# Local transformer stage: scores in one block ahead of the first mixture, fourth rotation ahead of the maxima, gate and value pairs early in their step

## The chip, the core and the metric

The kernel runs on one core of a Trainium2 chip. The metric is the device time of one execution in microseconds (us); lower is better. PE is the engine for matrix products, with PEld its weight loads; DVE, ACT and POOL are the vector, scalar and GpSimd engines, SP issues the transfers.

## What is computed

The reference is a chain of layers over 4,096 tokens of 128 channels (16 sequences of 256). The change touches one stage of it, a local transformer of six layers, each an attention over windows of 32 tokens and a gated feed-forward:

```python
q = l2norm(q) * qs;  k = l2norm(k) * ksc          # 16 heads of 64
q = q * cos * scale + rotate_half(q) * sin * scale
k = k * cos * inv + rotate_half(k) * sin * inv
sim = einsum('bhwie,bhwje->bhwij', bq, bk2) * 8   # a window against itself and the one before
attn = softmax(where(mask, -max, sim), -1)
x = x + (attn @ v) @ Wo
hg = layernorm(shift_tokens(x)) @ W1 + b1;  a, gate = split(hg, 2)
x = x + a * gelu(gate) @ W2 + b2
```

## The kernel before

Everything is float32. A layer is cut into 32 tiles of 128 tokens, so the stage has 192 tiles, and one **step** of the loop starts one tile. A tile passes through five steps: in step n the engines project tile n (`project`, four units of 512 columns: two for q, two for k), transpose q and k of tile n-2 (`turn_qk`) and compute its scores (`scores`), transpose the probabilities of tile n-3 (`turn_probs`) and mix its inputs with them (`mix`, two pieces), and multiply tile n-4 with the product of value and output weights (`project_out`, four parts). Four tiles make a group for the feed-forward. `group_at(n, lag)` says in which steps a group has work: the row statistics at lag 9, the transposed rows at lag 11, gate and value (`hidden`, three chunks, in each a gate matmul of 512 columns and a value matmul) at lag 12, the second product (`project_hidden`) at lag 13. So the steps come in four kinds: n mod 4 = 0 has `hidden`, 1 has `project_hidden`, 2 has neither, 3 has the transposed rows; odd steps also transpose the next input (`turn_x` on PE, `copy_x` on ACT). There are 48 groups, 45 of them in steps that still project.

Each engine works through its own queue in the order of the Python code; semaphores join the queues. Nothing reorders them. What ACT does for PE in a step: `square` of each projected unit, `copy_turned` of each transposed bank, the exponentials (`exps`), `copy_mixed` after each mixture, `gelu`. DVE: `rotate` of each unit (two products with the tables, then the sum of squares), `shift_scores` (two maxima, two subtractions), in the next step `sum_probs`, then `gate_hidden`, which multiplies value and gelu. POOL adds and normalises the rotated units and the probabilities.

Three sets of PSUM banks tie them together. All transposes share one bank (`turn_bank`); the two score banks are read by `shift_scores`; and projections, gates, values and `project_hidden` alternate over two ring banks, the next use of a bank waiting for its reader two entries earlier. That order is written out in `add_ring`, with the semaphore that each entry frees.

The lines the text speaks of: L1123 the projection, L1131 the transposes of q and k, L1142 and L1150 the mask and the 64 small score matmuls (each shown as two in the trace), L1159 the transposed probabilities, L1174 the mixture, L1186 `project_out`, L1215 the transposed rows, L1224 gate and value, L1113 `turn_x`; on ACT L1307 `square`, L1336 `exps`, L1344 `copy_mixed`, L1299 and L1300 `copy_x`, L1376 the table load after the last gelu; on DVE L1508 and L1512 the two products of `rotate`.

Of the kernel before, what the change touches and what calls it, by code (L numbers as in the profile page):

```python
# [23 lines left out]
TPB = SEQ // P  # L24
# [861 lines left out]
def local_transformer_stage(core):  # L886
# [8 lines left out]
    Q, K = 0, 1  # L895
    core.x_in_memory = dram["L0_attn_x"].rearrange("b (t p) c -> p (b t) c", p=P)
    with ExitStack() as ctx:
# [114 lines left out]
        with nc.Block() as block:  # L1012
# [93 lines left out]
            def _(pe):  # L1106
# [28 lines left out]
                def scores(i):  # L1135
                    b, t = i // TPB, i % TPB
                    pe.wait_ge(sem["copied"], copied_at["k", i, 1])
# [7 lines left out]
                    for j in range(PAIRS):  # L1145
# [7 lines left out]
                    last.then_inc(sem["scored"], 1)  # L1153
# [85 lines left out]
                for n in range(LAST_STEP):  # L1239
                    now = lambda lag: 0 <= n - lag < TILES  # L1240
                    if now(0):
                        project(n, 0)
                    if now(2):
                        turn_qk(n - 2, "q", 0)
                    if now(0):
                        project(n, 1)
                    if now(2):
                        turn_qk(n - 2, "q", 1)
                    if now(4):
                        project_out(n - 4, 0)  # L1250
                    if now(2):
                        turn_qk(n - 2, "k", 0)
                    if now(4):
                        project_out(n - 4, 1)
                    if now(2):
                        turn_qk(n - 2, "k", 1)
                    if now(0):
                        project(n, 2)
                    if now(3):
                        turn_probs(n - 3, 0)  # L1260
                    if now(2):
                        scores(n - 2)
                    if now(0):
                        project(n, 3)
# [19 lines left out]
                    if group_at(n, 12) is not None:  # L1284
                        hidden(group_at(n, 12), 1)
                    if starts(n, 3) is not None:
                        multiply_weights(n // NT)
                    if group_at(n, 12) is not None:
                        hidden(group_at(n, 12), 2)
# [4 lines left out]
            def _(act):  # L1294
# [73 lines left out]
                def gelu(q, c):  # L1368
                    n, k = INS[c], CH * q + c
                    act.wait_ge(sem["gate_done"], k + 1)  # L1370
# [10 lines left out]
                for n in range(LAST_STEP):  # L1381
                    now = lambda lag: 0 <= n - lag < TILES
                    if now(0):
                        square(n, 0)
# [4 lines left out]
                    if now(0):  # L1389
                        square(n, 1)  # L1390
                    if now(2):
                        copy_turned("q", n - 2, 1)
                        copy_turned("k", n - 2, 0)
                        copy_turned("k", n - 2, 1)
                    if now(0):
                        square(n, 2)
                    if now(3):
                        copy_turned("p", n - 3, 0)
                    if now(0):
                        square(n, 3)  # L1400
# [5 lines left out]
                    if group_at(n, 12) is not None:  # L1406
                        nc.scalar.preload_act_table_set("gelu_and_others")
# [9 lines left out]
                    if group_at(n, 12) is not None:  # L1417
# [3 lines left out]
                    if group_at(n, 12) is not None:  # L1421
                        gelu(group_at(n, 12), 1)
                    if starts(n, 3) is not None:
                        copy_products(n // NT)
                    if group_at(n, 12) is not None:
                        gelu(group_at(n, 12), 2)
# [69 lines left out]
            def _(dve):  # L1496
# [95 lines left out]
                for n in range(LAST_STEP):  # L1592
# [7 lines left out]
                    if now(0):  # L1600
                        rotate(n, 0)
                        rotate(n, 1)
# [8 lines left out]
                    if group_at(n, 12) is not None:  # L1611
                        gate_hidden(group_at(n, 12))
# [1363 lines left out]
```

## Time and profile before

| what | value |
|---|---|
| median of 3 runs | 5454.93 us (5452.17 to 5469.91) |
| profiled execution | 5467.54 us, its span 5465.7 us |
| PE busy | 4689.4 us, 86% of the span |
| DVE, ACT, POOL busy | 68%, 52%, 51% |
| granted clock of PE, mean | 0.935 |
| the stage | first projection at 219.7 us, last at 3551 us |

The shares are means over all stages. What the change can do is decided in the stage between 220 and 3,600 us, where the projections of the 192 tiles stand.

### The profile page before, as it was taken

How to read it: one execution, taken by the hardware profiler on the slowest of the kernel's cores; microseconds unless marked ns; L12 is line 12 of the kernel's file. 1: busy time of each engine (PE TensorE's matmuls, PEld its weight loads, DVE VectorE, ACT ScalarE, POOL GpSimd, SP SyncE). 2: the span in 40 equal slices, each digit the busy share in tenths (PEclk: the TensorE clock that was granted, in tenths of full speed). 3: DMA queues.
4: the chain of work that ended last, by engine and by line, in shares of the span. 5: the costliest groups of instructions: out<-in, count | busy, mean ns of one | idle time of the engine just before them, and what ended most of it. 6: DMA issues, size and time to landing. Idle time of an engine off the chain costs nothing. (4 is left out here: it accounts for less than half of the span.)

```text
span 5465.7 us, 143416 instructions
## 1 busy us (share of the span) xinstructions
PE 4689.4 (86%) x57103; PEld 3331.9 (61%) x57103; DVE 3691.6 (68%) x8589; ACT 2815.7 (52%) x6208; POOL 2812.9 (51%) x3349
## 2 busy tenths in 40 slices
PE   7699999999999999999999999956284999945896
PEld 3366666666666666666666666644263666623665
DVE  7777777777777777777777777747724656667443
ACT  2266666666666666666665665631023666641342
POOL 4476676767667677766776676711022333311000
PEclk9899999999999999999999999977587999967898
DMA  0211111111111111111111110000211000000002
GB/s 21 71 29 25 25 34 37 25 25 34 29 28 25 33 33 29 25 34 32 28 23 35 25 27 21 17 21 6 68 52 31 2 2 1 1 24 13 26 28 58
DMA packets 312164, 150.62 MB, mean 28 GB/s; under 512 B 146143, under 2 KB 301003, under 8 KB 311243
## 3 DMA queue, kind: packets, MB, share of 16 engines
q1 hardware_dynamic: 309451, 137.20, 10.4%
q8 instruction: 461, 7.55, 0.6%
q0 software_dynamic: 2048, 4.20, 0.3%
q14 instruction: 204, 1.67, 0.1%
HBM read 101.10 MB, written 27.41 MB: 24 GB/s over the span
## 5 line engine op out<-in xcount | busy, mean ns | idle before, releaser
L1436 POOL TENSOR_TENSOR loc_a<-loc_a,loc_b 128x512 f32<-128x512 f32 x768 | 977.7, 1276 | 236.3 <-DVE loc_b L1512 235.6
L1123 PE MATMUL psum<-loc_wqk,loc_xt 128*128 128x512 f32 x1536 | 828.5, 622 | 15.1 <-issue 4.6
L1186 PE MATMUL psum<-loc_m,xn_rows 128*128 128x128 f32 x6144 | 825.2, 278 | 5.0 <-DVE y_rows L1544 3.1
L1307 ACT ACTIVATE loc_sq<-psum 128x512 f32<-128x512 f32 x768 | 455.4, 593 | 685.2 <-PE psum L1123 684.6
L1461 POOL TENSOR_TENSOR loc_a<-loc_a,loc_rn 128x512 f32<-128x512 f32 x768 | 786.0, 1046 | 0.1
L1186 PEld LDWEIGHTS psum<-loc_m,xn_rows 128*128 128x128 f32 x6144 | 755.4, 193 | 47.5 <-issue 44.7
L1508 DVE TENSOR_TENSOR loc_a<-psum,loc_rope 128x512 f32<-128x512 f32 x768 | 523.4, 681 | 336.0 <-ACT loc_sq L1307 323.6
L1468 POOL TENSOR_TENSOR xn_cols<-xn_cols,loc_rec 128x512 f32<-128x512 f32 x384 | 394.0, 1047 | 665.3 <-DVE loc_rec L1539 664.9
L1512 DVE TENSOR_TENSOR loc_b<-psum,loc_rope 128x512 f32<-128x512 f32 x768 | 520.6, 678 | 0.0
L1344 ACT COPY xn_rows<-psum 128x512 f32<-128x512 f32 x768 | 411.9, 588 | 204.0 <-PE psum L1174 200.8
L1516 DVE TENSOR_REDUCE loc_n<-loc_sq 128x8 f32<-128x512 f32 x768 | 516.8, 673 | 0.0
L1131 PEld LDWEIGHTS psum<-ident,loc_a 128*128 128x128 f32 x3072 | 339.4, 141 | 275.2 <-issue 262.2
L1131 PE MATMUL psum<-ident,loc_a 128*128 128x128 f32 x3072 | 478.4, 279 | 13.9 <-ACT loc_qt L1325 7.9
L1174 PE MATMUL psum<-xn_cols,loc_x 64*128 64x256 f32 x3072 | 436.7, 402 | 22.8 <-ACT xn_rows L1344 21.9
L769 POOL TENSOR_TENSOR l2a_p<-l2a_p,l2a_rec 128x256 f32<-128x256 f32 (+1 forms) x256 | 211.7, 827 | 439.3 <-DVE l2a_rec L756 439.3
L1325 ACT COPY loc_kt<-psum 128x512 f32<-128x512 f32 x384 | 225.1, 586 | 314.3 <-PE psum L1131 314.3
L1150 PE MATMUL psum<-loc_kt,loc_qt 64*32 64x64 f32 x24576 | 293.8, 225 | 79.7 <-issue 79.6
L1150 PEld LDWEIGHTS psum<-loc_kt,loc_qt 64*32 64x32 f32 x24576 | 281.4, 105 | 94.2 <-issue 83.9
L1174 PEld LDWEIGHTS psum<-xn_cols,loc_x 64*128 64x128 f32 x3072 | 272.9, 186 | 89.0 <-issue 48.5
L1159 PEld LDWEIGHTS psum<-ident,xn_cols 128*128 128x128 f32 x1536 | 178.4, 142 | 238.8 <-issue 238.6
L1523 DVE TENSOR_REDUCE loc_top<-psum 128x8 f32<-128x512 f32 x384 | 245.6, 680 | 82.7 <-PE psum L1150 82.7
L1123 PEld LDWEIGHTS psum<-loc_wqk,loc_xt 128*128 128x128 f32 x1536 | 232.6, 191 | 109.2 <-issue 50.8
(370 smaller groups left out, 8551.6 us busy)
## 6 DMA issues: line engine op xcount, KB each, us to landing
loc_x<-loc_shifted SPq DMA_DIRECT2D x192, 256.0 KB, 4.0
loc_shifted<-y_rows SPq DMA_DIRECT2D x144, 64.0 KB
loc_wqk<-in_L_ffn_Wqkv SPq DMA_DIRECT2D x24, 256.0 KB, 3.8
x_rows<-y_rows SPq DMA_DIRECT2D x96, 64.0 KB
x_rows<-y_rows SPq DMA_DIRECT2D x96, 63.5 KB
moe_w<-in_L_ffn_W SPq DMA_DIRECT2D x16, 256.0 KB, 4.7
l3a_qk<-l3a_rot SPq DMA_DIRECT2D x16, 256.0 KB, 2.1
grp_w<-in_L_ffn_W SPq DMA_DIRECT2D x16, 256.0 KB, 4.1
```

The source lines that it names most:

```text
L1123: nc.tensor.matmul(ring("p", i, unit), xt[:, b % 2, t * P:(t + 1) * P], wqk[:, unit * 512:(unit + 1) * 512], start=True, stop=True).then_i ...
L1131: last = nc.tensor.transpose(turn_bank[:, j * P:(j + 1) * P], a[:, (UNITS * i + unit) % (3 * UNITS), j * P:(j + 1) * P], core.ident[:, :])
L1150: last = nc.tensor.matmul(score_bank[h][32 * w:32 * w + 32, 64 * j:64 * j + 64], qt[rows_h, i % 2, j, 32 * w:32 * w + 32], kt[rows_h, b % ...
L1174: last = nc.tensor.matmul(u_bank[h][:, 256 * v:256 * v + 256], x2[rows_h, b % 3, WPT * t + w, :], pt[rows_h, i % 2, :, 32 * w:32 * w + 32] ...
L1186: last = nc.tensor.matmul(y_bank[:, 0:P], u[:, i % 2, h // 2, h % 2, :], m[:, h, :], start=(h == 0), stop=(h == HEADS - 1))
L1307: nc.scalar.activation(sq[:, g % 2, :], ring("p", i, unit), ACT.Square).then_inc(sem["squared"], 1)
L1344: nc.scalar.copy(to, u_bank[h].rearrange("p (w j q) -> p w j q", w=2, j=PAIRS)).then_inc(sem["u_copied"], 1)
L1436: nc.gpsimd.tensor_tensor(part, part, b_[:, g % 2, :], ALU.add).then_inc(sem["added"], 1)
L1461: nc.gpsimd.tensor_tensor(part, part, rn[:, i % 2, 8 * unit:8 * unit + 8].rearrange("p (h e) -> p h e", e=1).to_broadcast([P, 8, DH]), ALU ...
L1508: nc.vector.tensor_tensor(a[:, g % (3 * UNITS), :].rearrange("p (h d) -> p h d", d=DH), src.rearrange("p (h d) -> p h d", d=DH), cos, ALU. ...
L1512: nc.vector.tensor_tensor(b_[:, g % 2, :].rearrange("p (h s d) -> p h s d", s=2, d=32), halves, sin, ALU.mult).then_inc(sem["rotated"], 1)
L1516: nc.vector.tensor_reduce(n2[:, i % 2, 8 * unit:8 * unit + 8], sq[:, g % 2, :].rearrange("p (h d) -> p h d", d=DH), AX.X, ALU.add).then_in ...
```

## The change

On PE the scores, which stood between the two transposes of the probabilities, now stand after the second of them and after part 2 of `project_out`, directly ahead of the first mixture. Their mask matmuls are a function of their own, `mask_scores`. The three chunks of `hidden` move from the end of their step to between the q and k transposes, and so ahead of the two k projections; the ring entries move with them. On ACT the exponentials go behind `copy_mixed` 0 and `copy_x`, and the gelus and their table loads follow the early chunks. On DVE the fourth rotation goes ahead of `shift_scores`, which comes last in the projections' part of the step, and `gate_hidden` follows the second rotation. The transfers and POOL's queue keep their order.

```diff
@@ add_ring
             if n < TILES:
-                for unit in range(UNITS):
+                for unit in (Q0, Q1):
+                    add_ring(("p", n, unit), "rotated", UNITS * n + unit + 1)
+            if group_at(n, 12) is not None:
+                for c in range(CH):
+                    add_ring(("gate", group_at(n, 12), c), "gelu_done", CH * group_at(n, 12) + c + 1)
+                    add_ring(("value", group_at(n, 12), c), "h_ready", CH * group_at(n, 12) + c + 1)
+            if n < TILES:
+                for unit in (K0, K1):
                     add_ring(("p", n, unit), "rotated", UNITS * n + unit + 1)
...
-            if group_at(n, 12) is not None:
-                for c in range(CH):
-                    add_ring(("gate", group_at(n, 12), c), "gelu_done", CH * group_at(n, 12) + c + 1)
-                    add_ring(("value", group_at(n, 12), c), "h_ready", CH * group_at(n, 12) + c + 1)
@@ PE
-                def scores(i):
-                    b, t = i // TPB, i % TPB
-                    pe.wait_ge(sem["copied"], copied_at["k", i, 1])
+                def mask_scores(i):
+                    t = i % TPB
                     if i >= 1:
                         pe.wait_ge(sem["shifted"], 2 * i)
...
+                def scores(i, pairs):
+                    b, t = i // TPB, i % TPB
+                    if pairs.start == 0:
+                        pe.wait_ge(sem["copied"], copied_at["k", i, 1])
+                    for j in pairs:
...
                     if now(4):
                         project_out(n - 4, 0)
+                    if group_at(n, 12) is not None:
+                        hidden(group_at(n, 12), 0)
...
                         turn_probs(n - 3, 0)
-                    if now(2):
-                        scores(n - 2)
...
+                    if now(2):
+                        mask_scores(n - 2)
+                        scores(n - 2, range(0, 8))
                     if now(3):
                         mix(n - 3, 0)
-                    if group_at(n, 12) is not None:
-                        hidden(group_at(n, 12), 0)
@@ ACT
                         copy_turned("p", n - 3, 1)
-                    if now(2):
-                        exps(n - 2, 0)
-                        exps(n - 2, 1)
...
                         copy_x((n + 1) // 2)
-                    if group_at(n, 12) is not None:
-                        gelu(group_at(n, 12), 0)
+                    if now(2):
+                        exps(n - 2, 0)
+                        exps(n - 2, 1)
                     if now(3):
                         copy_mixed(n - 3, 1)
@@ DVE
+                    if group_at(n, 12) is not None:
+                        gate_hidden(group_at(n, 12))
                     if group_at(n, 9) is not None:
                         measure_rows(group_at(n, 9))
                     if now(0):
-                        rotate(n, 2)
+                        rotate(n, K0)
+                        rotate(n, K1)
                     if now(2):
                         shift_scores(n - 2)
-                    if now(0):
-                        rotate(n, 3)
-                    if group_at(n, 12) is not None:
-                        gate_hidden(group_at(n, 12))
```

The instructions of PE in a step with `hidden`, from the first transpose of the probabilities (`xn_cols`) on, before (`loc_w` are the feed-forward's weights, `loc_m` those of `project_out`):

```order
L1159 MATMUL psum<-ident,xn_cols 128x128 x4
L1142 MATMUL psum<-loc_window_mask,loc_pick 32x512 x8
L1150 MATMUL psum<-loc_kt,loc_qt 32x64 x64
L1123 MATMUL psum<-loc_wqk,loc_xt 128x512
L1159 MATMUL psum<-ident,xn_cols 128x128 x4
L1186 MATMUL psum<-loc_m,xn_rows 128x128 x4
L1174 MATMUL psum<-xn_cols,loc_x 128x256 x4
L1224 MATMUL psum<-x_rows,loc_w 128x512 x2
L1186 MATMUL psum<-loc_m,xn_rows 128x128 x4
L1174 MATMUL psum<-xn_cols,loc_x 128x256 x4
```

The same place of the changed kernel:

```order
L1168 MATMUL psum<-ident,xn_cols 128x128 x4
L1127 MATMUL psum<-loc_wqk,loc_xt 128x512
L1168 MATMUL psum<-ident,xn_cols 128x128 x4
L1195 MATMUL psum<-loc_m,xn_rows 128x128 x4
L1145 MATMUL psum<-loc_window_mask,loc_pick 32x512 x8
L1158 MATMUL psum<-loc_kt,loc_qt 32x64 x64
L1183 MATMUL psum<-xn_cols,loc_x 128x256 x4
L1195 MATMUL psum<-loc_m,xn_rows 128x128 x4
L1183 MATMUL psum<-xn_cols,loc_x 128x256 x4
```

The scores have gone behind the last projection, the second transpose and part 2 of `project_out`; the gate and value matmuls are gone from between the mixtures. They now stand earlier in that step, from the second q projection on:

```order
L1127 MATMUL psum<-loc_wqk,loc_xt 128x512
L1135 MATMUL psum<-ident,loc_a 128x128 x4
L1195 MATMUL psum<-loc_m,xn_rows 128x128 x4
L1233 MATMUL psum<-x_rows,loc_w 128x512 x2
L1135 MATMUL psum<-ident,loc_a 128x128 x4
L1195 MATMUL psum<-loc_m,xn_rows 128x128 x4
L1233 MATMUL psum<-x_rows,loc_w 128x512 x2
```

Each pair (gate, value) has one transpose and one part of `project_out` between it and the next. On ACT, from the last copy of transposed probabilities of a step with transposed rows to the first square of the next step, before:

```order
L1325 COPY xn_cols<-psum 128x512
L1336 ACTIVATE xn_cols<-xn_cols 128x8x64 x2
L1365 ACTIVATE x_rows<-psum,loc_shift,loc_gain 128x512
L1344 COPY xn_rows<-psum 128x2x8x32 x2
L1299 COPY loc_xt<-psum 64x256
L1300 COPY loc_xt<-psum 64x255
L1344 COPY xn_rows<-psum 128x2x8x32 x2
L1307 ACTIVATE loc_sq<-psum 128x512
```

And now:

```order
L1335 COPY xn_cols<-psum 128x512
L1375 ACTIVATE x_rows<-psum,loc_shift,loc_gain 128x512
L1354 COPY xn_rows<-psum 128x2x8x32 x2
L1309 COPY loc_xt<-psum 64x256
L1310 COPY loc_xt<-psum 64x255
L1346 ACTIVATE xn_cols<-xn_cols 128x8x64 x2
L1354 COPY xn_rows<-psum 128x2x8x32 x2
L1317 ACTIVATE loc_sq<-psum 128x512
```

The two exponentials have gone from ahead of the first pair of mixture copies to behind the input copies, directly ahead of the second pair.

## Rows read from the trace of the kernel before

**Rows 1.** The page: busy time, share of the span and instructions.

```profile
PE 4689.4 (86%) x57103; PEld 3331.9 (61%) x57103; DVE 3691.6 (68%) x8589; ACT 2815.7 (52%) x6208; POOL 2812.9 (51%) x3349
```

**Rows 2.** Windows of 1,000 us inside the stage, with granted clock and DMA share.

```profile
2000.00:3000.00 1000.00, 963.85 (x13008) 682.69 (x13007) 749.40 (x1391) 616.43 (x1184) 705.46 (x865) 1.00 0.13 30
```

**Rows 3.** The waits of PE, 300 to 3550 us: total, times, longest (us).

```profile
PE psum L1150 <- issue: 76.5, 53, 2.1
PE psum L1174 <- ACT xn_rows L1344: 19.5, 76, 0.5
...
PE psum L1113 <- ACT x_rows L1365: 6.5, 26, 0.3
```

**Rows 4.** The timeline of PE, 2008 to 2030: start, us, operation, count.

```profile
2008.09 0.63 PE L1159 MATMUL psum<-ident,xn_cols 128*128 128x128 f32 x4
...
2008.87 1.46 PE L1150 MATMUL psum<-loc_kt,loc_qt 64*32 64x64 f32 x128
2010.26 1.13 PE L1123 MATMUL psum<-loc_wqk,loc_xt 128*128 128x512 f32 x2
2011.22 0.60 PE L1159 MATMUL psum<-ident,xn_cols 128*128 128x128 f32 x4
2011.66 1.06 PE L1186 MATMUL psum<-loc_m,xn_rows 128*128 128x128 f32 x8
2012.64 0.63 PE L1215 MATMUL psum<-ident,loc_rows 128*128 128x128 f32 x4
2013.20 1.14 PE L1174 MATMUL psum<-xn_cols,loc_x 64*128 64x256 f32 x8
...
2016.89 1.12 PE L1123 MATMUL psum<-loc_wqk,loc_xt 128*128 128x512 f32 x2
...
2019.73 1.06 PE L1186 MATMUL psum<-loc_m,xn_rows 128*128 128x128 f32 x8
...
2029.08 1.98 PE L1224 MATMUL psum<-x_rows,loc_w 128*128 128x512 f32 x4
```

**Rows 5.** The timeline of PE, end of the step that starts at 2054.56.

```profile
2065.57 1.14 PE L1174 MATMUL psum<-xn_cols,loc_x 64*128 64x256 f32 x8
...
2067.97 1.14 PE L1174 MATMUL psum<-xn_cols,loc_x 64*128 64x256 f32 x8 [0.18 <-ACT xn_rows L1344]
```

**Rows 6.** The timeline of ACT, 2012 to 2037.

```profile
2012.56 1.23 ACT L1336 ACTIVATE xn_cols<-xn_cols 128x512 f32<-128x512 f32 x2
...
2014.38 1.07 ACT L1344 COPY xn_rows<-psum 128x512 f32<-128x512 f32 x2
2015.34 0.37 ACT L1299 COPY loc_xt<-psum 64x256 f32<-64x256 f32 x1
2015.73 0.37 ACT L1300 COPY loc_xt<-psum 64x255 f32<-64x255 f32 x1
...
2018.05 0.60 ACT L1307 ACTIVATE loc_sq<-psum 128x512 f32<-128x512 f32 x1
...
2036.68 1.28 ACT L1376 ACT_TABLE_LOAD   x1
```

**Rows 7.** The timeline of DVE, 2018 to 2022.

```profile
2018.68 0.69 DVE L1508 TENSOR_TENSOR loc_a<-psum,loc_rope 128x512 f32<-128x512 f32 x1 [2.09 <-ACT loc_sq L1307]
...
2021.08 0.68 DVE L1512 TENSOR_TENSOR loc_b<-psum,loc_rope 128x512 f32<-128x512 f32 x1
```

**Rows 8.** The timeline of all engines, 2143 to 2148.

```profile
2143.11 0.63 PE L1159 MATMUL psum<-ident,xn_cols 128*128 128x128 f32 x4
...
2143.89 1.32 PE L1150 MATMUL psum<-loc_kt,loc_qt 64*32 64x64 f32 x113
...
2146.85 0.34 PE L1150 MATMUL psum<-loc_kt,loc_qt 64*32 64x64 f32 x15 [1.64 <-issue]
```

**Rows 9.** Transfers in 2144 to 2147: busy tenths in 40 slices, queue.

```profile
DMA  0009000000000000000000000000000000000000
...
q8 instruction: 1, 0.02, 2.7%
```

More of the change, by code:

```diff
@@ L895, in local_transformer_stage @@
     Q, K = 0, 1
+    Q0, Q1, K0, K1 = range(UNITS)
     core.x_in_memory = dram["L0_attn_x"].rearrange("b (t p) c -> p (b t) c", p=P)
@@ L1144, in scores @@
                                              skip_group_check=True)
-                    for j in range(PAIRS):
+                def scores(i, pairs):
[3 more added lines that the diff above has]
+                    for j in pairs:
                         for w in range(WPT):
@@ L1152, in scores @@
                                                         start=False, stop=True, skip_group_check=True)
-                    last.then_inc(sem["scored"], 1)
+                    if pairs.stop == PAIRS:
+                        last.then_inc(sem["scored"], 1)
                 def turn_probs(i, half):
@@ L1241, in _ @@
                     if now(0):
-                        project(n, 0)
+                        project(n, Q0)
                     if now(2):
@@ L1254, in _ @@
                         project_out(n - 4, 1)
+                    if group_at(n, 12) is not None:
+                        hidden(group_at(n, 12), 1)
                     if now(2):
                         turn_qk(n - 2, "k", 1)
+                    if group_at(n, 12) is not None:
+                        hidden(group_at(n, 12), 2)
                     if now(0):
-                        project(n, 2)
+                        project(n, K0)
                     if now(3):
                         turn_probs(n - 3, 0)
-                    if now(2):
-                        scores(n - 2)
                     if now(0):
-                        project(n, 3)
+                        project(n, K1)
                     if now(3):
@@ L1369, in gelu @@
                     n, k = INS[c], CH * q + c
+                    if c == 0:
+                        nc.scalar.preload_act_table_set("gelu_and_others")
                     act.wait_ge(sem["gate_done"], k + 1)
@@ L1383, in _ @@
                     if now(0):
-                        square(n, 0)
+                        square(n, Q0)
                     if now(2):
@@ L1389, in _ @@
                     if now(0):
-                        square(n, 1)
+                        square(n, Q1)
                     if now(2):
                         copy_turned("q", n - 2, 1)
+                    if group_at(n, 12) is not None:
+                        gelu(group_at(n, 12), 0)
+                    if now(2):
                         copy_turned("k", n - 2, 0)
+                    if group_at(n, 12) is not None:
+                        gelu(group_at(n, 12), 1)
+                    if now(2):
                         copy_turned("k", n - 2, 1)
+                    if group_at(n, 12) is not None:
+                        gelu(group_at(n, 12), 2)
                     if now(0):
-                        square(n, 2)
+                        square(n, K0)
                     if now(3):
@@ L1399, in _ @@
                     if now(0):
-                        square(n, 3)
+                        square(n, K1)
                     if now(3):
                         copy_turned("p", n - 3, 1)
-                    if now(2):
-                        exps(n - 2, 0)
-                        exps(n - 2, 1)
-                    if group_at(n, 12) is not None:
-                        nc.scalar.preload_act_table_set("gelu_and_others")
                     if group_at(n, 11) is not None:
@@ L1416, in _ @@
                         copy_x((n + 1) // 2)
-                    if group_at(n, 12) is not None:
-                        gelu(group_at(n, 12), 0)
+                    if now(2):
+                        exps(n - 2, 0)
+                        exps(n - 2, 1)
                     if now(3):
                         copy_mixed(n - 3, 1)
-                    if group_at(n, 12) is not None:
-                        gelu(group_at(n, 12), 1)
                     if starts(n, 3) is not None:
                         copy_products(n // NT)
-                    if group_at(n, 12) is not None:
-                        gelu(group_at(n, 12), 2)
             @block.gpsimd
@@ L1600, in _ @@
                     if now(0):
-                        rotate(n, 0)
-                        rotate(n, 1)
+                        rotate(n, Q0)
+                        rotate(n, Q1)
+                    if group_at(n, 12) is not None:
+                        gate_hidden(group_at(n, 12))
                     if group_at(n, 9) is not None:
```

5 lines of the change are left out of this document (1 added, 4 removed).

## The prediction

> **What bounds the kernel now.** I read the page first. PE is busy for 86% of the span, DVE for 68%, ACT and POOL for about half [rows 1]. These are means over stages, so I took the windows of the stage next. Between 2,000 and 3,000 us PE is busy for 964 of 1,000 us at a granted clock of 1.00, which is the 2.4 GHz level, and DVE for 749 [rows 2]. The reader should see that PE is the bound here and that nearly nothing is left to win from waits: about 4% of some 3,330 us.
>
> The waits of PE say what that rest is [rows 3]. The largest is no wait for an engine: 53 times, 76.5 us in all, PE stops ahead of a score matmul and the releaser is "issue". The mixtures wait 19.5 us for ACT's copies, and the input transpose 6.5 us for the copy of the transposed rows. The order in which PE's matmuls stand is otherwise free of waits. So the change, which only reorders, can gain from these three and from the gaps between kinds of matmul, and it can lose by putting something on PE too near to what it needs.
>
> **The long stop inside the scores.** Scores are 128 matmuls and as many weight loads in 1.46 us (2008.87), against 8 matmuls in 1.06 us for a part of `project_out` [rows 4]. In the step at 2143 the first 113 run through, and the last 15 start at 2146.85, after 1.64 us of idleness [rows 8]. Within 2144 to 2147 exactly one transfer started, in the fourth slice of 75 ns, so near 2144.25, and it is of the instruction queue [rows 9]. It precedes the restart by 2.6 us. I read it as a piece of PE's program that came late: scores use up instructions far faster than anything else here, and the piece after them was asked for 1.1 us after the transpose at 2143.11 began, which is the last matmul ahead of the scores that must wait for another engine (it needs the bank that ACT has just copied). If PE's queue is released at such a wait and then runs freely, the time from that transpose to the end of the scores is what covers the transfer. That release is my inference from one stop and not a row.
>
> **The steps of the change.**
>
> *Scores behind `project_out` 2.* The last waiting matmul ahead of the scores becomes the second transpose of the probabilities, and part 2 of `project_out`, which waits for nothing, stands between. It takes 0.98 us (2011.66 to 2012.64) [rows 4]. By my reading a stop of 1.44 us (76.5 / 53) shrinks to about 0.46. This does not hold in steps with transposed rows, a quarter of all, because the row transposes also wait and come last, as close to the scores as before. Three quarters of 76.5 us is 57; a third of it remains, 18, and I add 4 for stops that now begin a little earlier in the program. The term is **-35 us**. Its bounds are 0, if the transfer is asked for elsewhere, and -76.5, if all stops go.
>
> The page "Runtime: NRT & Kernel Launch" of the Trainium skill, section Instruction fetch mechanics, says that an engine's program is refilled in 16 KiB blocks and that crossing into a new block is mostly hidden. Rows 8 show a block of about that size (0.02 MB) that is not hidden. By that rule the order would not matter and this term would be 0.
>
> *Switches of shape.* A transpose followed by a matmul of its own shape takes 0.44 us to the next start (2011.22 to 2011.66), followed by the mixture (64 rows high) 0.56 (2012.64 to 2013.20) [rows 4]. So entering another shape costs about 0.12. Before, a step changes shape into the scores, out of them, into and out of each mixture: six times. Now scores and first mixture touch, five times. What scores to mixture costs is not in the trace; if it is as dear as leaving the scores was, one change of 0.12 is saved; if touching kinds that both differ cost double, nothing is. I take half, 0.06 in 190 steps, **-11 us**, bounds -23 and +23.
>
> The page "TensorEngine Tiling (Array Packing)" of the Trainium skill, section Key Properties, says that a change of tiling mode drains the engine. The 0.12 us agrees in sign, and by the rule this term would be one drain less, -23.
>
> *Mixture to mixture.* The second mixture needs the copy of the first. In a step with neither rows nor `hidden` it starts 2.40 us after the first (2065.57 to 2067.97) with a wait of 0.18 [rows 5]. Its own work in between is 1.07 and 0.98, so 2.05, and the wait costs 0.35 in starts. In the steps with `hidden` a gate and value pair of 1.98 us stood between and hid this. It is moved away, so these steps now pay 0.35 too: 45 times, **+16 us**. In the other direction, with `exps` behind `copy_mixed` 0 and the row copy no longer queued behind `exps`, the waits for late copies go: the 6.5 us of `turn_x`, and of the 19.5 us of the mixtures all but the 0.18 in 48 plain steps, 11 us. Together **-17 us** [rows 3, 5].
>
> *`exps` behind `copy_x`.* This is where I expect a new wait. Take a step with transposed rows, first mixture at 0. ACT starts its copy at 1.18 (2014.38 less 2013.20), the input copy 0.96 later (2015.34) and is done with its two parts at 2.90; the exponentials take 1.15 to the next start; so `copy_mixed` 1 starts at 4.05, and the square of the next step 1.04 later, 5.09 (before, 2018.05 less 2013.20 is 4.85, but with the mixtures 2.63 apart) [rows 4, 6]. The next step starts at 2.40 + 1.06 = 3.46. So the first square comes 1.63 after its start instead of 1.16, and rotation follows 0.63 later (2018.05 to 2018.68) at 2.26. DVE has ended `sum_probs` and the store by then, at about 1.8, so the later maxima cost nothing more. The second rotation's products end 3.07 after the first's start (2018.68 to 2021.08 and 0.68 more) [rows 7], at 5.33.
>
> *Gate and value early.* Nearly all hidden steps follow such a step. The first value matmul takes the ring bank that the second rotation reads. PE reaches `project_out` 0 at 2.84 (2019.73 less 2016.89), the gate 0.95 later (a part of `project_out` takes 0.98 to the next start), and the value 0.93 after that (the four matmuls of a gate and value pair last 1.98), at 4.72 [rows 4]. It waits until 5.33 and 0.05 more: 0.63 us, 45 times, **+28 us**. Bounds: if squares were not late, 0.2 us, +9; if the chain slips by the 1.28 us of a table load [rows 6] as well, 1.9 us, +86. What is queued behind the value: the k transposes, and so the rest of the step. The later pairs have a transpose and a part of `project_out` between them, 1.4 us, which covers the gelu of 0.7 and DVE's product of 0.75; I find no wait. The first table load runs while PE is at the value; the second ends about 0.1 us after the k projection it delays, **+3 us**.
>
> *Fourth rotation ahead of the maxima.* In the plain steps DVE ends the fourth rotation about when the scores end, and next needs its result a step later. The cover is DVE's idle quarter (68% busy); I cost it at nothing. Were the cover gone, maxima that start 0.5 late in 190 steps would still pass 1.9 us of slack before the k projection.
>
> **Sum.** -35 - 11 + 16 - 17 + 28 + 3 = -16 us on the profiled execution of 5467.5, so 5451. That execution lies 12.6 us above the median of the runs shown, so the forecast is **5439 us**.
>
> **The rivals.**
>
> *The stop inside the scores stays as it is* (0 in place of -35). For it: the release at a waiting matmul is inferred. Against: the 1.1 us between that transpose and the request. Time: 5439 + 35 = 5474, 0.35% slower.
>
> *The early gates chain up.* One mechanism on the other side: the ring in a hidden step runs q0, q1, gate, value, and each value waits for a reader on DVE, whose queue holds the second rotation first. If the wait at the first value is not 0.6 but 1.9 us, since the chain of exponentials, squares and rotations slips, the step gets 1.3 us longer, 45 times +58: 5497, 0.8% slower. It decides from a wait of 1.0 us on. For it: there are six links. Against: each has its row.
>
> *The stops vanish* (-76 in place of -35): the output projection covers them wholly, rows steps too: 5398, 1.0% faster. Against: in rows steps nothing is different.
>
> *Nothing measurable happens*: gains and losses cancel, near 5455. That is the upper part of my likeliest case.
>
> **How the numbers follow.** This kernel's measurement can tell about 0.3%, 16 us. My forecast's mechanisms together: 0.50, with a range of its own from 5420 to 5460. The unchanged stop 0.22, the chained gates 0.16, the vanished stops 0.12. Faster by over 0.3%: half and a little of the first, and all of the last, 0.42. Within 0.3%: the rest of the first and part of the second, 0.32. Slower 0.26. The range that leaves out 2 in 10 is 5398 to 5492.
>
> **What would show each step.** In the changed profile the waits of PE should show: the issue wait ahead of a score matmul near 40 us, most of its members under 1 us, the long ones in steps with transposed rows; the wait of the gate or value line for DVE's `rotate` product near 25 us, 45 times; no wait of `turn_x` for the row copy; mixtures 2.40 apart in every kind of step. The square that opens a hidden step should start 1.6 us after it. The prediction is wrong if the issue wait is unchanged, if the value waits over 1 us, or if a wait of a k projection for gelu or DVE shows up.

## The result and the profile after

| | before | after |
|---|---|---|
| median | 5455.42 us (7 runs, 5451.96 to 5469.91) | 5440.65 us (7 runs, 5434.99 to 5445.98) |
| profiled execution, its span | 5467.54, 5465.7 us | 5434.99, 5433.2 us |
| masks of the first tile to masks of the last | 3337.4 us | 3310.0 us |

The ratio of after to before is 0.9961, with a 95% interval from 0.9951 to 0.9972. That is 0.4% faster, against the 5439 us forecast. The profiled executions lie 32.5 us apart, 27.4 of them between the first and the last masks.

The page, busy time of each engine, answers to [rows 1]:

```profile
PE 4672.1 (86%) x57069; PEld 3322.5 (61%) x57103; DVE 3743.8 (69%) x8589; ACT 2824.6 (52%) x6208; POOL 2803.4 (52%) x3349
```

The window of 1,000 us, as in [rows 2]: PE is still the bound, and still at a granted clock of 1.00.

```profile
2000.00:3000.00 1000.00, 965.31 (x13018) 682.27 (x13017) 766.07 (x1391) 624.23 (x1191) 699.96 (x860) 1.00 0.13 29
```

The waits of PE, 300 to 3550 us, as in [rows 3]:

```profile
PE psum L1158 <- issue: 52.9, 61, 2.0
PE psum L1135 <- ACT loc_qt L1335: 17.0, 39, 1.2
PE psum L1183 <- ACT xn_rows L1354: 16.6, 92, 0.5
...
PE psum L1233 <- DVE loc_b L1524: 6.9, 42, 0.2
```

Here the reader is to see four things. The stops inside the scores fell from 76.5 to 52.9 us in all; they happen more often (61 times for 53) and are shorter. The wait of the input transpose for the row copy has gone. The first value matmul (L1233) waits in 42 of 45 hidden steps, as forecast, but 0.16 us by this view and not 0.63 (in starts it is 0.43 late, see below). And there is a wait that nobody forecast: a q transpose (L1135) for ACT's copy of the one before it.

The timeline of PE over the scores of a step with rows, and the start of the hidden step behind it:

```profile
2201.89 0.63 PE L1224 MATMUL psum<-ident,loc_rows 128*128 128x128 f32 x4
2202.45 0.41 PE L1145 MATMUL psum<-loc_window_mask,loc_pick 64*32 64x512 bf16 x8
2202.67 1.34 PE L1158 MATMUL psum<-loc_kt,loc_qt 64*32 64x64 f32 x115
2205.29 0.34 PE L1158 MATMUL psum<-loc_kt,loc_qt 64*32 64x64 f32 x13 [1.28 <-issue]
2205.56 1.13 PE L1183 MATMUL psum<-xn_cols,loc_x 64*128 64x256 f32 x8
...
2207.96 1.13 PE L1183 MATMUL psum<-xn_cols,loc_x 64*128 64x256 f32 x8
2209.02 1.13 PE L1127 MATMUL psum<-loc_wqk,loc_xt 128*128 128x512 f32 x2
2209.98 0.60 PE L1135 MATMUL psum<-ident,loc_a 128*128 128x128 f32 x4
2210.42 1.02 PE L1127 MATMUL psum<-loc_wqk,loc_xt 128*128 128x512 f32 x2
2211.86 0.63 PE L1135 MATMUL psum<-ident,loc_a 128*128 128x128 f32 x4 [0.41 <-ACT loc_qt L1335]
```

The transfers in 2202 to 2206, as in [rows 9]: one, in the tenth slice of 0.1 us, near 2202.9.

```profile
DMA  0000000007000000000000000000000000000000
...
q8 instruction: 1, 0.02, 1.8%
```

It starts 1.0 us after the row transpose at 2201.89 began and 2.4 us ahead of the restart, as the 1.1 and 2.6 us of before [rows 8, 9]. This is not one case: each of the 52 stops before and 61 after (300 to 3520 us) has an instruction transfer ahead of it. It starts 1.12 us (the middle value) after the last transpose ahead of the scores before and 1.03 after, and 2.4 us ahead of the restart in both. The timeline of ACT in the same place tells why the q transpose waits:

```profile
2206.74 1.07 ACT L1354 COPY xn_rows<-psum 128x512 f32<-128x512 f32 x2 [3.41 <-PE psum L1183]
...
2208.48 1.15 ACT L1346 ACTIVATE xn_cols<-xn_cols 128x512 f32<-128x512 f32 x2
2209.66 1.07 ACT L1354 COPY xn_rows<-psum 128x512 f32<-128x512 f32 x2
2210.61 0.62 ACT L1317 ACTIVATE loc_sq<-psum 128x512 f32<-128x512 f32 x1
2211.10 0.61 ACT L1335 COPY loc_qt<-psum 128x512 f32<-128x512 f32 x1
```

The square starts 1.59 us into the hidden step (2209.02 to 2210.61; 1.63 was forecast). The copy of turned q stands behind it and ends at 2211.7, and the second transpose uses the bank that it empties.

The length of a step, from its first projection to the next step's, over the timeline of PE from 300 to 3520 us (mean us, 40 to 45 steps a kind): hidden 20.38 before and 20.80 after, `project_hidden` 18.21 and 17.68, plain 15.00 and 14.65, with rows 16.05 and 15.79. So the hidden steps lost 0.42 and the others gained 0.53, 0.35 and 0.26.

### The profile page after: what moved, and what is told of

Its sections match the earlier page's. It is cut to its first block and busy times, and to the rows that moved or that the text cites. A ratio compares the mean times of both kernels' runs of the same rounds, so it can differ in the third digit from the quotient of the medians.

```text
span 5433.2 us, 143191 instructions
## 1 busy us (share of the span) xinstructions
PE 4672.1 (86%) x57069; PEld 3322.5 (61%) x57103; DVE 3743.8 (69%) x8589; ACT 2824.6 (52%) x6208; POOL 2803.4 (52%) x3349
## 5 line engine op out<-in xcount | busy, mean ns | idle before, releaser
L1127 PE MATMUL psum<-loc_wqk,loc_xt 128*128 128x512 f32 x1536 | 814.6, 613 | 10.7 <-ACT loc_m L1366 4.6
L1135 PEld LDWEIGHTS psum<-ident,loc_a 128*128 128x128 f32 x3072 | 347.0, 141 | 332.4 <-issue 322.0
L1135 PE MATMUL psum<-ident,loc_a 128*128 128x128 f32 x3072 | 476.3, 278 | 24.8 <-ACT loc_qt L1335 23.1
L1168 PEld LDWEIGHTS psum<-ident,xn_cols 128*128 128x128 f32 x1536 | 165.3, 141 | 271.0 <-issue 270.9
L1183 PEld LDWEIGHTS psum<-xn_cols,loc_x 64*128 64x128 f32 x3072 | 279.9, 186 | 81.1 <-issue 53.5
```

The source lines that it names most:

```text
L1127: nc.tensor.matmul(ring("p", i, unit), xt[:, b % 2, t * P:(t + 1) * P], wqk[:, unit * 512:(unit + 1) * 512], start=True, stop=True).then_i ...
L1135: last = nc.tensor.transpose(turn_bank[:, j * P:(j + 1) * P], a[:, (UNITS * i + unit) % (3 * UNITS), j * P:(j + 1) * P], core.ident[:, :])
L1183: last = nc.tensor.matmul(u_bank[h][:, 256 * v:256 * v + 256], x2[rows_h, b % 3, WPT * t + w, :], pt[rows_h, i % 2, :, 32 * w:32 * w + 32] ...
```

## The experiments

Each ratio is against the kernel before in the same batch of runs: a median of 5461.55 us beside `near`, `rotate_back`, `exps_first` and `shift128`, 5459.65 beside `hidden_only`, `hidden_back` and the two of heads, 5471.65 beside the other four. So compare ratios, not medians. A difference to the changed kernel is the difference of two such ratios, each with an interval of its own, and is good to about 10 us. Waits are those of PE from 300 to 3550 us unless another window is named.

**1. Scores without `project_out` 2 ahead of them.**

```diff
 turn_probs(n - 3, 1)
+mask_scores(n - 2)
+scores(n - 2, range(0, 8))
 project_out(n - 4, 2)
...
-mask_scores(n - 2)
-scores(n - 2, range(0, 8))
```

> The changed kernel with the scores directly behind the second transpose of the probabilities, ahead of part 2 of project_out. Only the 0.98 us of that part between the last waiting matmul and the scores is taken away. Theory (a piece of PE's program is asked for when that waiting matmul is released, and what lies between covers its transfer): the idle time ahead of score matmuls goes from 52.9 us back to about 80, each stop in steps without row transposes is longer by about 0.9 us (1.4 to 1.7 instead of 0.5 to 1.2), and in steps with row transposes, where part 2 and the rows now follow the scores, nothing gets shorter. Time +25 to +30 us over the changed kernel, about 5468. Rival (the stops do not depend on what stands ahead): idle time 50 to 55 us, time within 8 us of 5441.

Measured: 5525.29 us, 1.0114 (1.0098 to 1.0131), some 83 us over the changed kernel by the ratios. The stops came as the theory had them (80.9 us for about 80; the middle stop in steps without rows is 1.39 us), but the time is much dearer than either theory. Its waits:

```profile
PE psum L1158 <- issue: 80.9, 58, 2.0
...
PE psum L1195 <- issue: 9.4, 12, 1.3
```

and its timeline of PE in a step with neither rows nor `hidden`:

```profile
2005.73 0.63 PE L1168 MATMUL psum<-ident,xn_cols 128*128 128x128 f32 x4
2006.29 0.41 PE L1145 MATMUL psum<-loc_window_mask,loc_pick 64*32 64x512 bf16 x8
2006.52 1.46 PE L1158 MATMUL psum<-loc_kt,loc_qt 64*32 64x64 f32 x128
2007.90 1.16 PE L1195 MATMUL psum<-loc_m,xn_rows 128*128 128x128 f32 x8
2008.99 1.13 PE L1183 MATMUL psum<-xn_cols,loc_x 64*128 64x256 f32 x8
```

The stops grow by 37 us (90.3 with those that now fall into `project_out`, against 53.5). The rest is shape, in starts: transpose to masks 0.56 and `project_out` to mixture 1.09, where the changed kernel has transpose to `project_out` 0.46 and `project_out` to masks 0.99. That is 0.20 in each of some 145 steps and 0.14 in those with rows, 35 us. Together 72, and the profiled spans differ by 75.7. So both the cover of `project_out` and the scores' place beside the mixture carry the gain. The transfers of its 57 stops still start 1.00 us (middle value) behind that second transpose, which now stands directly ahead of the masks: they moved with the transpose and not with the scores.

**2. Fourth rotation behind the maxima again.**

```diff
 rotate(n, K0)
-rotate(n, K1)
 shift_scores(n - 2)
+rotate(n, K1)
```

> The changed kernel with the fourth rotation behind the maxima and subtractions again. The prediction costed this move at nothing. Theory: DVE gets through the maxima at the same time, but the row sums of the next step and with them its first rotation come behind 1.8 us of rotation, so the first value matmul of a hidden step waits about 0.9 us longer (45 times, 40 us) and nothing else changes: 5475 to 5485. Rival (the rotation's place is free as costed): within 8 us of 5441.

Measured: 5504.38 us, 1.0073 (1.0053 to 1.0093).

```profile
PE psum L1127 <- ACT loc_kt L1335: 19.3, 29, 0.7
PE psum L1127 <- DVE loc_b L1524: 18.7, 60, 0.7
PE psum L1233 <- DVE loc_b L1524: 16.7, 44, 0.6
```

Steps with rows are 1.24 us longer (17.03 for 15.79), hidden ones 0.24, the others at most 0.07: nearly all of the 67 us by which the spans differ. The theory was wrong on the place: it put 40 us on the first value, whose wait grew by 10 (6.9 to 16.7), and nothing on the k projections, which wait 38 us. With late scores, the rotation behind the maxima comes late, and ACT and PE's k projections of the next step with it.

**3. The same edit in the kernel before.**

```diff
 rotate(n, 2)
+rotate(n, 3)
 shift_scores(n - 2)
-rotate(n, 3)
```

> The kernel before with the fourth rotation ahead of the maxima and nothing else. Theory: each order of DVE fits only its own order of PE. There the scores are done about one projection ahead of the fourth rotation's input, so the maxima, differences and exps come some 1.8 us later, ACT copies the mixtures late and the second mixture waits: 0.3 to 1 us in most of 187 steps, 5490 to 5560. Rival: VectorE idles for a quarter of the time and takes the rotation at no cost in either order: 5459 within 5.

Measured: 6375.45 us, 1.1644 (1.1621 to 1.1668). The sign is the theory's, the size far beyond it. Waits of PE from 300 to 4500 us, in a stage that is now 4,261 us long:

```profile
PE psum L1174 <- ACT xn_rows L1344: 420.2, 139, 3.3
PE psum L1113 <- ACT x_rows L1365: 152.6, 45, 3.5
```

The maxima wait for a rotation whose projection stands behind the scores; `exps` waits for them (3.26 us at 2010.48), and the mixture's copy stands behind `exps`. A single step, in windows with PE's busy time first and its granted clock third from the end:

```profile
2004.00:2009.00 5.00, 5.00 (x130) 3.89 (x121) 4.17 (x8) 1.13 (x3) 5.00 (x6) 1.00 0.02 3
2009.80:2012.80 3.00, 0.00 (x0) 0.02 (x1) 1.24 (x3) 2.32 (x5) 1.31 (x2) 0.84 0.00 0
2012.80:2017.00 4.20, 4.19 (x18) 3.43 (x19) 0.00 (x0) 1.56 (x4) 0.00 (x0) 0.50 0.00 0
...
2019.40:2025.00 5.60, 5.60 (x39) 4.25 (x38) 5.27 (x11) 3.02 (x7) 2.80 (x6) 1.00 0.18 41
```

After the wait of 3 us the granted clock is 0.50, the 1.2 GHz level, for 4.2 us or more. The two waits are 573 us, 547 more than before [rows 3]; that leaves some 375 of the 924 by which the stage grew. The windows over the whole stage, from the first masks to the last, say what they are; the kernel before, then this one:

```profile
249.00:3586.40 3337.40, 3195.76 (x43416) 2266.38 (x43416) 2475.77 (x4590) 2043.93 (x3923) 2335.86 (x2854) 1.00 0.12 29
```

```profile
249.00:4509.90 4260.90, 3551.61 (x43415) 2486.21 (x43414) 2512.71 (x4590) 2053.88 (x3923) 2331.79 (x2854) 0.90 0.10 22
```

PE is busy 356 us longer with the same matmuls, at a mean granted clock of 0.90 for 1.00. So 356 of the 924 us are slower matmuls and 568 are idle time.

**4. `exps` ahead of `copy_x`.**

```diff
 copy_mixed(n - 3, 0)
-copy_x((n + 1) // 2)
 exps(n - 2, 0)
 exps(n - 2, 1)
+copy_x((n + 1) // 2)
```

> The changed kernel with the exponentials ahead of the input copy instead of behind it on ACT. Theory (the late squares of a hidden step come from the exponentials behind the input copy): the waits of the q transpose for ACT in hidden steps (15.8 us, 38 times, in the changed kernel) go, about 0.4 us in each of 45 steps; in return the first projection after each odd step waits for the input copy, by about 0.7 us in 93 steps. Sum +65 less 18, about +45 us: 5485. Rival (the exponentials are in nobody's way): the q transpose still waits 15 us, time within 8 us of 5441.

Measured: 5445.42 us, 0.9968 (0.9951 to 0.9984), no different from the changed kernel, where the theory had +45. The q transpose's wait is gone, as it says, and another took its place; but the projection waits 38 times and not 93:

```profile
PE psum L1127 <- ACT loc_xt L1310: 17.3, 38, 0.6
...
PE psum L1233 <- DVE loc_b L1524: 6.9, 41, 0.2
```

17.0 us for 17.3: PE waits for whatever ACT does last.

**5. ACT's copy of turned q ahead of the square, in hidden steps.**

```diff
+copy_turned("q", n - 2, 0)
 square(n, Q0)
-copy_turned("q", n - 2, 0)
```

> The changed kernel with ACT's first copy of turned q ahead of the first square in hidden steps alone. Theory: the wait of the second q transpose (0.41 us in 38 of 45 hidden steps) and the wait of the first value (0.16 us) are one lateness. The copy comes 0.5 us earlier and ends the first wait, but the square comes 0.5 us later, the first two rotations follow it, and the value waits for the second: its wait grows to 0.4 to 0.7 us, and the step is as long as now; time 5437 to 5447. Rival: the rotations have slack, the value's wait stays at 0.16, and 0.41 x 38 = 16 us go: 5425.

Measured: 5481.18 us, 1.0022 (1.0011 to 1.0034), some 33 us over the changed kernel by the ratios.

```profile
PE psum L1233 <- DVE loc_b L1526: 38.3, 85, 0.6
```

The q transpose's 17 us fell to 0.8, but now the first gate waits as well as the first value (85 times), and hidden steps take 21.56 for 20.80. So the two waits are one lateness, as the theory had it, but it is dearer on the side of the square: the step did not stay as long as it was, and the time is over the 5437 to 5447 forecast. The stops inside the scores are 64.0 us here for 52.9, for which I have no reason.

**6, 7. Each half alone.** `hidden_only` is the kernel before with `hidden`, `gelu` and `gate_hidden` early; `hidden_back` is the changed kernel with these three where they were.

```diff
 # hidden_only, against the kernel before, PE
 project_out(n - 4, 0)
+hidden(group_at(n, 12), 0)
 turn_qk(n - 2, "k", 0)
 project_out(n - 4, 1)
+hidden(group_at(n, 12), 1)
 turn_qk(n - 2, "k", 1)
+hidden(group_at(n, 12), 2)
...
 # hidden_back, against the changed kernel: the reverse
```

> The kernel before with only gate and value pairs, gelus and the product moved early in their step; scores, exponentials and fourth rotation stay. Theory by the decomposition of the changed kernel: a hidden step pays 0.35 us between its mixtures and about 0.2 for the first value, and saves about 0.35 because the pairs no longer stand next to mixtures of another shape; the code stops stay at 76 us. Sum +0.2 us times 45, about +10: 5465. Rival (my prediction's terms, with no saving of shapes and the late squares): +28 +16 +3, about 5500.

> The changed kernel with only gate and value pairs, gelus and the product back at the end of their step (the exponentials, now late, must come ahead of the table load for gelu). Theory: hidden steps lose the waits at the q transpose and the first value (0.8 us) and the 0.35 between mixtures, but the table load of 1.28 us and the gelus now stand behind the late exponentials, and the second gate's ring bank waits for the first gelu: about 0.5 to 1.0 us. Net within 25 us of 5441, on either side. Rival (the early pairs only cost, 0.8 us in 45 steps): 5405. Other rival (late gelus delay the next step's squares and all rotations): over 5480.

Measured: 5454.73 us, 0.9991 (0.9981 to 1.0002), and 5453.54 us, 0.9987 (0.9976 to 0.9999). Waits of `hidden_only`, then of `hidden_back`:

```profile
PE psum L1153 <- issue: 66.6, 48, 2.4
PE psum L1177 <- ACT xn_rows L1347: 18.1, 94, 0.3
```

```profile
PE psum L1158 <- issue: 55.6, 67, 1.9
PE psum L1135 <- ACT loc_qt L1335: 17.5, 40, 1.2
PE psum L1233 <- ACT x_rows L1383: 15.7, 45, 0.4
```

Hidden steps take 20.32 us in the first and 21.09 in the second, against 20.38 before and 20.80 with both. For `hidden_only` the theory had some +10 us and the rival +45; it is 5 us less than before by the ratio, within its interval. The late scores alone gain 0.65 in `project_hidden` steps, 0.26 in plain ones and 0.38 in those with rows (53 us) and lose 0.71 in hidden ones (32). The early pairs give 0.29 of that back. The two halves sum to -0.22% by their ratios where both together give -0.39%; the intervals don't quite settle whether that is more than the sum. The stops are 66.6 us in `hidden_only`, 10 less than before, though nothing in its order of scores changed. How many pieces of the program end where they hurt differs from kernel to kernel, and a change of this size in the total of the stops can be luck.

**8, 9. Shorter work ahead of the masks.** `project_out` 2 takes three heads instead of four and part 3 five; in a second kernel two and six.

```diff
-for h in range(4 * part, 4 * part + 4):
+first = (0, 4, 8, 11, 16)
+for h in range(first[part], first[part + 1]):
```

> The changed kernel with the 16 heads of project_out split 4, 4, 3, 5 over its parts instead of 4 each: one head's two matmuls (0.25 us) move from ahead of the scores to between the mixtures. Theory: the wait between mixtures (0.35 us in starts in 94 even steps, 0.09 in 90 odd ones) shrinks by 0.25 and 0.09, 31 us; the stops in the scores get 0.25 us longer in the 45 or so steps without rows that stop, 10 us. Net -20: 5420. Rival (the mixtures' wait is not bound by what stands between): 5441 to 5450.

> The same with 4, 4, 2, 6: two heads moved. Theory: the wait between mixtures is gone (41 us), the stops are 0.5 us longer (20 us): net -20, 5420, like heads5. Rival (the stops do not depend on the distance): 5400.

Measured: 5443.69 us, 0.9967 (0.9955 to 0.9979), and 5449.7 us, 0.9981 (0.9970 to 0.9993). Both theories said 5420. The wait of the mixtures for the copy is gone in both, as meant (16.6 us), but nothing was gained. The stop inside the scores, with three heads and with two:

```profile
PE psum L1158 <- issue: 71.2, 72, 2.2
```

```profile
PE psum L1158 <- issue: 80.2, 66, 2.4
```

52.9, 71.2, 80.2: each head taken from ahead of the masks brings them 0.23 us nearer to the transpose. In steps without rows, where that transpose is the one of the probabilities, the middle stop is 0.61, 0.82 and 1.15 us with four, three and two heads; in steps with rows, where the row transposes stand between, it is 1.42, 1.42 and 1.49. That is the cover, measured in steps of one head. The stops take back 18 and 27 us. Part of the rest goes where the shorter part is no gain: the row transposes wait for ACT's copy ahead of them, with two heads visibly,

```profile
PE psum L1225 <- ACT xn_cols L1336: 14.9, 46, 0.4
```

and pay the longer part 3 behind it.

**10. Rows' transposes at the end of the step** (with their copy).

```diff
-turn_rows(group_at(n, 11))
 mask_scores(n - 2)
...
 mix(n - 3, 1)
+turn_rows(group_at(n, 11))
```

> The changed kernel with the rows' four transposes (and their copy) moved from just ahead of the masks to the end of their step. Theory: the instruction transfer that a score block needs starts about 1 us after the last transpose that PE had to wait for; in steps with rows that transpose is the rows' own, so the stops there (1.3 to 2.1 us, mean excess 0.64 us in 45 steps) should shrink to those of plain steps (0.5 to 1.2 us, mean excess 0.21): -17 us, of which the later squares of the next step may take back up to 0.3 us x 45 = 13; time 5425 to 5441. Rival: the length of a stop follows the place of the block's end in the scores alone; then the steps with rows keep their stops, and the time is 5441 to 5455.

Measured: 5448.51 us, 0.9958 (0.9943 to 0.9973), the same as the changed kernel. In steps with rows the middle stop fell from 1.42 to 0.81 us (18 stops of 24.5 us together, then 20 of 16.6), as the theory says. The stops of the other steps grew by as much (28.4 to 36.5 us), for no reason that I can name, and a transpose of q pays for the row copy:

```profile
PE psum L1158 <- issue: 53.1, 69, 1.7
PE psum L1135 <- ACT x_rows L1375: 42.2, 41, 1.3
```

**11, 12. The code moved along.** Waits that are already met, ahead of the stage on PE: 128, and 256.

```diff
+for _ in range(128):
+    pe.wait_ge(sem["padded"], 6)
 turn_x(0)
```

> The changed kernel with 128 waits on a semaphore that is already reached, ahead of PE's first matmul of the stage. They do no work and shift the rest of PE's program by 128 instructions. Theory (a stop comes where a fixed multiple of 256 instructions ends in the last third of a score block): none of the 63 steps that now stop stops again, about as many others do, and the time stays within 8 us of 5441 plus some 5 for the waits. Rival (the stops come from the step's own dependencies): the same steps stop.

> The changed kernel with 256 waits that are already met ahead of the stage on PE. In the run with 128 of them, PE's records held 64 more, one for two waits, all stops stayed at a count of 193 over a multiple of 256, and 68 of 69 lay in the steps that follow from the numbering of the changed kernel moved by 64. Theory: 256 waits make 128 more, all stops again sit at 193, and at least 9 of 10 lie in the steps computed with a shift of 128; the time is within 15 us of 5441, since only the phase has moved. Rival: the stops belong to steps, not to the count; then the steps of the changed kernel stop again, and the time is 5441 within 3.

Measured: 5446.38 us, 0.9974 (0.9958 to 0.9989), and 5468.15 us, 0.9989 (0.9978 to 1.0000). I numbered PE's records through: matmuls, weight loads and those of its sequencer, such as waits. In both kernels and in the changed one every restart within the scores has a number of 193 or 194 over a multiple of 256. The 128 waits show in the trace as 64 more records, so the shift was half of what I had expected. The forecast for `shift128` missed: 21 of the 57 steps with such a stop (0.3 us and longer) in the changed kernel stopped again, where it said none, and of the 62 steps in which such a number, moved by 128, falls 189 to 271 places behind the first mask, only 17 stopped. With the shift of 64, 68 of its 69 stops lie in the 87 of 186 steps where such a number falls 158 to 271 places behind the first mask. With 256 waits the shift is 128: 63 of 64 stops in 82 steps, and not one in the steps of the changed kernel. Of the 62 steps of the narrower band, 51 stopped. The stops therefore belong to the end of a piece of PE's program, 256 records long, and not to a step.

The added waits themselves cost the time. The input transpose that starts the stage waited 27.1 us; the same wait with 128 is 34.0:

```profile
PE psum L1117 <- issue: 34.0, 1, 34.0
```

and 41.0 with 256: 7 and 14 us, as much as the ratios say (0.13% and 0.28% of 5455). But the stops are 59.5 and 59.3 us in these kernels for 52.9 in the changed one. So where in the code the pieces end is worth some 7 us, less than the ratios can tell. How far the scores stand from the last waiting matmul is worth more.

## Why the prediction was right, point by point

**The stop inside the scores (-35).** The mechanism holds: experiments 1 and 8 to 12 show a piece of the program that is asked for near the last transpose that has to wait, and work ahead of the scores as its cover. The size was off: -24 us in the waits (76.5 to 52.9), -20 in starts; I take -22. Some 7 of it may be luck with the place where the pieces end (experiments 11 and 12). The middle stop in steps without rows fell from 1.46 to 0.61 us (0.46 was forecast), and in steps with rows only from 1.62 to 1.42. What failed is "I add 4 for stops that now begin a little earlier". With one more `project_out` part of running code ahead, a piece may now end from 147 places behind the first mask on and still stop PE (173 before), so there are 61 stops for 53. That the request follows the transpose shows in the transfers: in the kernel before, in the changed one, and in experiments 1, 8, 9 and 10, where from nothing to a whole part and the rows stand between transpose and masks, the middle transfer starts 1.00 to 1.12 us behind the transpose. That it is the transpose's wait that sets the request free is still inferred; no row names it, and no run took that wait away.

By the Trainium skill, "Runtime: NRT & Kernel Launch", section Instruction fetch mechanics, crossing a block is mostly hidden. The trace agrees for most blocks and not for these: the stage's 43,428 matmuls and as many weight loads are some 340 pieces of 256 records, 61 of them stop PE inside the scores, and 52.9 us of a stage of 3,310 are still lost to them.

**Switches of shape (-11).** The bound of -23 is the value. From the first transpose of the probabilities to the first mixture, with masks and scores taken out, PE takes 2.84 us where it took 2.95 (plain steps), and 3.34 for 3.50 with rows: some -22 us. Leaving the scores for the mixture takes 1.39, as leaving them for a projection did. Halving the term was wrong. By the Trainium skill, "TensorEngine Tiling (Array Packing)", section Key Properties, a change of tiling mode drains the engine, and one drain less fits the -22. But the count of changes is not the whole price: experiment 1 has six changes for the changed kernel's five, as the kernel before has, and there the one more costs 0.20 and not 0.11. Part of it is the way into the mixture, which takes 0.99 from a part of `project_out` behind a transpose in the kernel before and 1.09 from the same part behind scores in experiment 1. Why, no run shows.

**Mixture to mixture (+16), late copies (-17).** Both held: the two mixtures start 2.40 us apart in the median of every kind of step (before: 3.87 in hidden steps, 2.78 in `project_hidden` ones, 2.40 in plain ones, 2.59 in those with rows), and the input transpose waits for no copy.

**Late squares, first value (+28).** The square came 1.59 us into the step, 1.63 forecast. The wait is in two places. What I had wrong in the path: I had only the ring of projections in the chain, and not the single bank of the transposes, behind whose copy the second q transpose stands. In starts that transpose is 0.35 late (mean) and the value 0.43 later than a pair without a wait (2.15 for 1.72): 0.78, or +35 us. The table load took 0.1 a step, +5 for +3. Experiments 4 and 5 show it to be one lateness of ACT.

**What was not foreseen: -16.** In the hidden steps the pairs used to stand beside mixtures and took 5.59 us (1.82 and 3.77); between `project_out`, transposes and projections they take 5.24. Of such a step 0.35 (q transpose), 0.43 (value) and 0.38 (between the mixtures) are added, and 0.35 (pairs), 0.24 (stops) and 0.11 (the rest) taken away: 0.46, and 0.42 is measured.

**Fourth rotation (0).** The value is right for this order: `project_hidden`, plain and rows steps got shorter and no k projection waits for DVE. The reason given, DVE's idle quarter, is no cover by itself: experiment 3 leans on the same idle quarter and costs 16%. "Maxima 0.5 late would still pass 1.9 us of slack" missed where there is none. In experiment 2 the late rotation costs 1.24 us in steps with rows. What makes it free is that the rotation's input is ready before the scores are.

**Sum.** Terms as measured: -22 - 22 + 16 - 17 + 35 + 5 - 16 = -21 us, against -16 forecast and -27 between the masks of the profiled executions; some 6 of these are in no term. The ratio says -21 (0.39% of 5455) and the medians -15. The forecast of 5439 was hit so closely (5440.65) by luck, because the errors (+13, -11, +7, +2, -16) cancel.

## What to carry to other kernels

Ask of every order what each in-order engine still has to do when the bound engine comes to its next wait, and move work on all engines together: the rotation costs nothing in one pair of orders, 1% in another and 16% in a third. Blocks of very small matmuls run through their code faster than anything else here (128 with their weight loads in 1.46 us). Put work that waits for nothing between them and the last matmul that waits: 0.98 us of it took the middle stop from 1.46 to 0.61 us. Their place beside the other small shape gave some 22 us more. Before taking a wait away, look whose lateness it is: experiments 4, 5, 8 and 9 each removed one, and none gave anything back.

## What the runs showed of the hardware

The stops of PE for code lie a multiple of 256 records apart, and PE restarts about 2.4 us after an instruction transfer of 0.02 MB starts (the middle of 52 stops before and 61 after). Waits that are already met are not free: 128 of them took 7 us ahead of the stage (34.0 for 27.1), and 256 took 14. A wait of PE of 3.05 us for another engine took the granted clock from 1.00 to 0.50, and eight mixture matmuls that last 1.13 us took 2.08 behind it, whereas the mixture behind a stop of 1.28 us for code took its 1.13.
